# Score sweeps of a two-layer graph attention: tiles handed over in pairs

**Profiler page.** One profiled execution on the slowest core, in us unless ns is written; L12 is line 12 of the kernel. 1 busy time (PEld: TensorE's weight loads), 2 busy tenths in 40 slices (PEclk: granted clock), 3 DMA queues, 4 the chain that ended last, 5 costly groups with the idle time before them and its releaser, 6 DMA issues.

```text
span 5692.2 us, 74772 instructions
## 1 busy us (share of the span) xinstructions
PE 2944.2 (52%) x16751; PEld 2075.4 (36%) x16761; DVE 3043.3 (53%) x5706; ACT 958.8 (17%) x3580; POOL 3763.9 (66%) x4244
## 2 busy tenths in 40 slices
PE   3443344443333473044448776588897655544334
PEld 2333244433332463044433332233355433443333
DVE  9888622222223488133338888888516656881111
ACT  1121000000000100000014554477500000550000
POOL 1788777767777777777747775477416775007775
PEclk9975555555555555566559998799998776776666
DMA  1202111121112383133334444122128998551122
GB/s 57 67 23 56 50 48 48 48 43 26 26 26 20 47 114 54 27 81 82 79 62 124 129 129 124 33 59 59 35 83 275 337 329 289 192 174 50 51 51 51
DMA packets 292230, 520.81 MB, mean 91 GB/s; under 512 B 88170, under 2 KB 161120, under 8 KB 285408
## 3 DMA queue, kind: packets, MB, share of 16 engines
q1 hardware_dynamic: 166440, 284.29, 17.7%
q0 software_dynamic: 125728, 235.82, 16.8%
HBM read 418.05 MB, written 101.80 MB: 91 GB/s over the span
## 4 chain that ended last, share of the span: by engine, by line
POOL 47%; issue 29%; DVE 10%; PE 7%; ACT 2%; DVEq 2%; DMA 1%; POOLq 1%; ACTq 0%; SPq 0%; PEldq 0%
POOL work L714 32%; POOL rec_by_dst L674 6%; POOL rec_by_src L674 4%; PE ps L2049 3%; POOL acc L714 3%; DVE acc L1359 2%; POOL idx_slot L708 1%; ACT work L1686 1%; PE ps L2036 1%; PE ps L1855 1%; PE ps L2107 1%; DVE work L848 1%; DVE work L897 1%; DVE work L953 1%; DVEq L399 0%
## 5 line engine op out<-in xcount | busy, mean ns | idle before, releaser
L1790 PE MATMUL ps<-work 128*128 128x128 f32 (+1 forms) x2496 | 657.9, 446 | 704.4 <-DMA work<-t_v,idx_slot 367.1
L714 POOL DMA_INDIRECT work<-t_v,idx_slot x832 | 843.7, 1014 | 240.1 <-issue 221.5
L714 POOL DMA_INDIRECT work<-t_h,idx_slot x832 | 808.9, 972 | 240.1 <-issue 222.0
L1790 PEld LDWEIGHTS ps<-work 128*128 128x128 f32 x2496 | 586.9, 330 | 752.0 <-issue 728.0
L953 DVE TENSOR_TENSOR work<-rec_d,iota_f 128x1024 f32<-128x1024 f32 (+1 forms) x208 | 254.1, 1222 | 618.9 <-PE ps L1790 443.7
L953 DVE TENSOR_TENSOR work<-rec_s,iota_f 128x1024 bf16<-128x1024 f32 x104 | 127.4, 1225 | 802.7 <-PE ps L1790 802.1
L674 POOL DMA_INDIRECT rec_by_src<-sc_rec_s,sc_idx x392 | 420.4, 1072 | 113.3 <-issue 104.3
L714 POOL DMA_INDIRECT work<-t_xl,idx_slot x416 | 409.6, 985 | 120.1 <-issue 111.0
L674 POOL DMA_INDIRECT rec_by_dst<-sc_rec_d,sc_idx x392 | 403.0, 1028 | 113.3 <-issue 104.6
L2015 PE MATMUL ps<-big,work 128*128 x832 | 390.8, 613 | 133.8 <-DVE work L1303 129.0
L2036 PE MATMUL ps<-work 128*128 128x512 f32 x832 | 389.5, 608 | 79.7 <-DVE work L1347 54.5
(11 more groups left out here) (393 smaller groups left out, 6121.1 us busy)
## 6 DMA issues: line engine op xcount, KB each, us to landing
work<-rows_of_v_by_position SPq DMA_DIRECT2D x52, 1024.0 KB
work<-relT_by_dst SPq DMA_DIRECT2D x156, 256.0 KB
rows_of_h_by_position<-work SPq DMA_DIRECT2D x52, 512.0 KB
work<-rows_of_h_by_position SPq DMA_DIRECT2D x52, 512.0 KB
rows_of_v_by_position<-work SPq DMA_DIRECT2D x26, 1024.0 KB
rows_of_v_by_position<-acc SPq DMA_DIRECT2D x26, 1024.0 KB
work<-t_v,idx_slot POOLq DMA_INDIRECT x832
work<-relT_by_src SPq DMA_DIRECT2D x52, 256.0 KB
```

What stands on the lines that cost most here:

```text
L714: nc.gpsimd.indirect_dma_start(to, None, table, bass.IndirectOffsetOnAxis(ap=idx_slot[:, h * HU + k:h * HU + k + 1], axis=0)).then_inc(s_g ...
L1790: ins = M.matmul(psum_blocks[:, ds(b, 1), 0:width], oh[:, s, :], ring[:, h * HU + k, 0:width].unsqueeze(1), start=False, stop=False)
```

**Timings so far.**

| | before |
|---|---|
| time, median of 3 runs | 5691.22 us (5689.79 to 5694.01) |
| profiled execution, own time | 5693.92 us |
| its span | 5692.2 us |
| busy: TensorE | 2944.2 us (52%) |
| busy: VectorE (DVE) | 3043.3 us (53%) |
| busy: ScalarE (ACT) | 958.8 us (17%) |
| busy: GpSimd (POOL) | 3763.9 us (66%) |
| chain that ended last | POOL 47%, issue 29%, DVE 10%, PE 7% |

**Task.**

```python
def transformer_conv(x, src, dst, Wq, bq, Wk, bk, Wv, bv, Ws, bs, H, C, concat):
    q = (x @ Wq + bq).reshape(n, H, C)
    k = (x @ Wk + bk).reshape(n, H, C)
    v = (x @ Wv + bv).reshape(n, H, C)
    alpha = jnp.einsum('ehc,ehc->eh', q[dst], k[src]) / jnp.sqrt(jnp.float32(C))
    amax = jax.ops.segment_max(alpha, dst, num_segments=n)
    p = jnp.exp(alpha - amax[dst])
    denom = jax.ops.segment_sum(p, dst, num_segments=n) + 1e-16
    out = jax.ops.segment_sum(p[:, :, None] * v[src], dst, num_segments=n)
    ...
h = transformer_conv(x, src, dst, Wq1, bq1, ..., 4, 128, True)
h = jax.nn.relu(h)
out = transformer_conv(h, src, dst, Wq2, bq2, ..., 2, 128, False)
```

**Change tried.** In both sweeps a pair of tiles takes the place of a tile as the unit of every signal. TensorE makes two products into two neighbouring banks and signals once; VectorE multiplies both tiles in one instruction and sums both in one; ScalarE (L2A) signals after the sums of two tiles. The PSUM banks and the slots of `prod` stay four, so two pairs are under way where there were four tiles. The next half's one-hots are made after the second pair's product and the first pair's sum, where they were made after the fourth tile's product and the third tile's sum.

```diff
+    PAIRS = HU // 2
...
+        def two(banks, j):
+            return banks[:, 2 * (j % 2):2 * (j % 2) + 2, :]
...
@@ scores_l2a
-                def total(k):
-                    dve.wait_ge(sig("L2A", "_multiplied"), m * HU + k + 5)
-                    V.tensor_reduce(aS[:, s * HU + k, 0:2], prod[:, k % 4, 0:2 * P].rearrange("p (h c) -> p h c", h=2), AX,
+                def total(j):
+                    dve.wait_ge(sig("L2A", "_multiplied"), m * PAIRS + j + 3)
+                    V.tensor_reduce(aS[:, s * HU + 2 * j:s * HU + 2 * j + 2, 0:2], two(prod, j)[:, :, 0:2 * P].rearrange("p k (h c) -> p k h c", h=2), AX,
                                     ALU.add).then_inc(sig("L2A", "_reduced"), 1)
...
-                for k in range(HU):
...
-                    V.tensor_tensor(prod[:, k % 4, :].rearrange("p (h c) -> p h c", h=4), q, g, ALU.mult).then_inc(sig("L2A", "_multiplied"), 1)
-                    if k > 0:
-                        total(k - 1)
-                    if k == 3 and nxt:
+                for j in range(PAIRS):
...
+                    V.tensor_tensor(two(prod, j).rearrange("p k (h c) -> p k h c", h=4), q, g, ALU.mult).then_inc(sig("L2A", "_multiplied"), 1)
+                    if j > 0:
+                        total(j - 1)
+                    if j == 1 and nxt:
                         one_hots_l2a(*nxt)
...
@@ scores_l2d
-                for k in range(HU):
-                    dve.wait_ge(sig("L2D", "_q"), m * HU + k + 1)
-                    q = ps[:, k % 4, 0:2 * P]
-                    V.tensor_tensor(q, q, kv_slots(h)[:, k, 0:256], ALU.mult).then_inc(sig("L2D", "_multiplied"), 1)
-                    if k > 0:
-                        total(k - 1)
-                    if k == 3 and nxt:
+                for j in range(PAIRS):
+                    dve.wait_ge(sig("L2D", "_q"), m * PAIRS + j + 1)
+                    q = two(ps, j)[:, :, 0:2 * P]
+                    V.tensor_tensor(q, q, kv_slots(h)[:, 2 * j:2 * j + 2, 0:256], ALU.mult).then_inc(sig("L2D", "_multiplied"), 1)
+                    if j > 0:
+                        total(j - 1)
+                    if j == 1 and nxt:
                         one_hots_l2d(*nxt)
...
@@ sum_heads (ScalarE)
-                for k in range(HU):
-                    act.wait_ge(sig("L2A", "_multiplied"), m * HU + k + 5)
-                    for hd in (2, 3):
...
+                for j in range(PAIRS):
+                    act.wait_ge(sig("L2A", "_multiplied"), m * PAIRS + j + 3)
+                    for k in (2 * j, 2 * j + 1):
+                        for hd in (2, 3):
...
                     ins.then_inc(ph("L2A_summed"), 1)
...
@@ queries_l2d (TensorE; queries_l2a alike, but waiting for _multiplied)
-                for k in range(HU):
-                    pe.wait_ge(sig("L2D", "_reduced"), m * HU + k + 1)
-                    last = M.matmul(ps[:, k % 4, 0:256].unsqueeze(1), ohT[:, s, k * P:(k + 1) * P], q2[:, ds(blocks[k], 1), :],
-                                    start=True, stop=True)
+                for j in range(PAIRS):
+                    pe.wait_ge(sig("L2D", "_reduced"), m * PAIRS + j + 1)
+                    for k in (2 * j, 2 * j + 1):
+                        last = M.matmul(ps[:, k % 4, 0:256].unsqueeze(1), ohT[:, s, k * P:(k + 1) * P], q2[:, ds(blocks[k], 1), :],
+                                        start=True, stop=True)
                     last.then_inc(sig("L2D", "_q"), 1)
```

More of the change, by code:

```diff
@@ L1294, in total @@
                                     ALU.add).then_inc(sig("L2A", "_reduced"), 1)
                 dve.wait_ge(s_gath[h], gathered("L2A", i))
-                for k in range(HU):
[L1298 to L1302, removed]
-                    V.tensor_tensor(prod[:, k % 4, :].rearrange("p (h c) -> p h c", h=4), q, g, ALU.mult).then_inc(sig("L2A", "_multiplied"), 1)
-                    if k > 0:
-                        total(k - 1)
-                    if k == 3 and nxt:
+                for j in range(PAIRS):
+                    dve.wait_ge(sig("L2A", "_q"), m * PAIRS + j + 1)
+                    q = two(ps, j).rearrange("p k (h c) -> p k h c", h=4)
+                    g = ring[:, h * HU + 2 * j:h * HU + 2 * j + 2, :].unsqueeze(2).to_broadcast([P, 2, 4, F])
+                    dve.wait_ge(ph("L2A_summed"), m * PAIRS + j + 1)
+                    dve.wait_ge(sig("L2A", "_reduced"), m * PAIRS + j + 1)
+                    V.tensor_tensor(two(prod, j).rearrange("p k (h c) -> p k h c", h=4), q, g, ALU.mult).then_inc(sig("L2A", "_multiplied"), 1)
+                    if j > 0:
+                        total(j - 1)
+                    if j == 1 and nxt:
@@ L1307, in scores_l2a @@
                         one_hots_l2a(*nxt)
-                total(HU - 1)
+                total(PAIRS - 1)
                 dve.sem_inc(ph("ring_free"), 1)
                 pl = looked_up("L2A", i, h)
-                dve.wait_ge(ph("L2A_summed"), m * HU + HU + 4)
-                dve.wait_ge(sig("L2A", "_reduced"), m * HU + HU + 4)
+                dve.wait_ge(ph("L2A_summed"), m * PAIRS + PAIRS + 2)
+                dve.wait_ge(sig("L2A", "_reduced"), m * PAIRS + PAIRS + 2)
                 V.tensor_tensor(alpha[:, tiles_of(i, h), :], aS[:, sl, :], pl, ALU.add).then_inc(sig("L2A", "_scored"), 1)
@@ L1411, in scores_l2d, with total @@
                 sl = slice(s * HU, (s + 1) * HU)
-                def total(k):
-                    dve.wait_ge(sig("L2D", "_multiplied"), m * HU + k + 5)
-                    V.tensor_reduce(aS[:, s * HU + k, 0:2], ps[:, k % 4, 0:2 * P].rearrange("p (h c) -> p h c", h=2), AX,
+                def total(j):
+                    dve.wait_ge(sig("L2D", "_multiplied"), m * PAIRS + j + 3)
+                    V.tensor_reduce(aS[:, s * HU + 2 * j:s * HU + 2 * j + 2, 0:2], two(ps, j)[:, :, 0:2 * P].rearrange("p k (h c) -> p k h c", h=2), AX,
                                     ALU.add).then_inc(sig("L2D", "_reduced"), 1)
                 dve.wait_ge(s_gath[h], gathered("L2D", i))
-                for k in range(HU):
-                    dve.wait_ge(sig("L2D", "_q"), m * HU + k + 1)
-                    q = ps[:, k % 4, 0:2 * P]
-                    V.tensor_tensor(q, q, kv_slots(h)[:, k, 0:256], ALU.mult).then_inc(sig("L2D", "_multiplied"), 1)
-                    if k > 0:
-                        total(k - 1)
-                    if k == 3 and nxt:
+                for j in range(PAIRS):
[5 more added lines that the diff above has]
+                    if j == 1 and nxt:
                         one_hots_l2d(*nxt)
-                total(HU - 1)
+                total(PAIRS - 1)
                 dve.sem_inc(ph("ring_free"), 1)
-                dve.wait_ge(sig("L2D", "_reduced"), m * HU + HU + 4)
+                dve.wait_ge(sig("L2D", "_reduced"), m * PAIRS + PAIRS + 2)
                 V.tensor_copy(alpha[:, tiles_of(i, h), 0:2], aS[:, sl, 0:2]).then_inc(sig("L2D", "_scored"), 1)
@@ L1629, in sum_heads @@
                 act.wait_ge(sig("L2A", "_scored"), m + 1)
-                for k in range(HU):
-                    act.wait_ge(sig("L2A", "_multiplied"), m * HU + k + 5)
-                    for hd in (2, 3):
-                        q = prod[:, k % 4, hd * P:(hd + 1) * P]
-                        ins = A.activation(q, q, ACT.Copy, accum_out=aS[:, s * HU + k, hd:hd + 1])
+                for j in range(PAIRS):
+                    act.wait_ge(sig("L2A", "_multiplied"), m * PAIRS + j + 3)
+                    for k in (2 * j, 2 * j + 1):
+                        for hd in (2, 3):
+                            q = prod[:, k % 4, hd * P:(hd + 1) * P]
+                            ins = A.activation(q, q, ACT.Copy, accum_out=aS[:, s * HU + k, hd:hd + 1])
                     ins.then_inc(ph("L2A_summed"), 1)
@@ L2003, in _ @@
             pe.sem_inc(sig("L2A", "_looked"), 2)
-            pe.sem_inc(ph("L2A_summed"), 4)
-            pe.sem_inc(sig("L2A", "_multiplied"), 4)
-            pe.sem_inc(sig("L2A", "_reduced"), 4)
+            pe.sem_inc(ph("L2A_summed"), 2)
+            pe.sem_inc(sig("L2A", "_multiplied"), 2)
+            pe.sem_inc(sig("L2A", "_reduced"), 2)
             def queries_l2a(i, h):
@@ L2012, in queries_l2a @@
                 pe.wait_ge(ph("rel_used"), rel_rounds["L2A"] * G * S4 + m + 3)
-                for k in range(HU):
-                    pe.wait_ge(sig("L2A", "_multiplied"), m * HU + k + 1)
-                    M.matmul(ps[:, k % 4, :].unsqueeze(1), ohT[:, s, k * P:(k + 1) * P], big[:, ds(blocks[k], 1), :],
-                             start=True, stop=True).then_inc(sig("L2A", "_q"), 1)
+                for j in range(PAIRS):
+                    pe.wait_ge(sig("L2A", "_multiplied"), m * PAIRS + j + 1)
+                    for k in (2 * j, 2 * j + 1):
+                        last = M.matmul(ps[:, k % 4, :].unsqueeze(1), ohT[:, s, k * P:(k + 1) * P], big[:, ds(blocks[k], 1), :],
+                                        start=True, stop=True)
```

(12 more changed lines are left out.)

**Outcome.** Slower: a run takes 2.5% more time than it did.

| | before | after |
|---|---|---|
| time, median | 5690.93 us (8 runs) | 5831.84 us (8 runs; 5825.81 to 5836.6) |
| ratio | | 1.0247, 95% interval 1.0236 to 1.0258 |
| profiled execution, own time | 5693.92 us | 5832.1 us |
| its span | 5692.2 us | 5830.4 us |

What follows compares the result with a forecast made beforehand. The prediction took GpSimd's fetches to bound both sweeps, leaving only the sweep ends to change: -0.5 us in L2A and +1 us in L2D. 5691.2 + 0.5 gave about 5691 us, range 5683 to 5699 us.

Steps and rivals of the forecast that it cites:

- GpSimd's fetches set the pace before: In both sweeps GpSimd sets the pace: 1.26 us a tile, 10.1 us a half in L2A, the same in L2D.
- a loop was seen: In L2D the product of pair j+1 needs TensorE's two matmuls, which need the sum of pair j-1; some 1 us wait.
- its price: In L2D, waits for TensorE before the third and fourth pairs: together under 1 us a half more.
- the slack: In L2D VectorE's wait for fetched rows, about 2.0 us a half, was to hold the added waits.
- Wrong by sign: L2A: In L2A VectorE saves some 0.5 us a half, which only lengthens its fetch wait; -0.5 us at the sweep's end.
- The strongest way to a slower end: Wider VectorE instructions double the excess of GpSimd's fetches, 832 x 28 ns: 5714 us; chance of over 0.2% slower 0.07.

**Why the prediction was wrong.**

The forecast was 5691 us (5683 to 5699), no change with a chance of 0.86; measured were 5831.84 us, a ratio of 1.0247 (1.0236 to 1.0258). Of the 138.2 us that the span grew, 132.6 lie in L2D, the score sweep of the second attention.

**The main cause.** The changed kernel has two pairs of PSUM banks in L2D, and VectorE sums a pair only after it has multiplied the next one. TensorE's matmuls for the pair after wait for that sum, and VectorE's next product waits for those matmuls. So matmuls (2.07 us a pair at TensorE's lower clock), product (0.7 us) and sum (0.7 us) follow one another: 3.54 us for a pair within a half. A half of eight tiles took 12.5 us on average, where GpSimd's fetches need 10.0 us. With the sum moved ahead of the next product, and nothing else, the kernel took 5703.73 us and L2D went from 648.9 to 516.5 us. With four pairs under way instead of two, and VectorE's order as changed, it took 5698.16 us and L2D 514.7 us. The wide instructions were the same in both, so their width is not the cause.

**Right: GpSimd's fetches set the pace before.** They needed 10.0 us a half, and GpSimd waited for a free slot only twice, 22.7 us at L2D's start and 0.3 us later. In the two kernels with an open loop they set the pace again. One reading was off without effect: a half's slots were said to be free three halves before they are needed, and the trace before shows two. VectorE began its last product from one half's slots at 4565.50 us, and GpSimd fetched into them again from 4585.30.

**Right, as far as it went: a loop was seen.** The prediction said that the product of pair j+1 needs two tiles of matmuls, which need the sum of pair j-1, the instruction just before.

**Wrong: its price.** The prediction put a wait of some 1 us before the fourth pair and a short one before the third, together under 1 us more a half. This is the step that failed, in three ways. First, the matmul's 631 ns was taken for a tile, some 1.3 us for a pair. The row counted 832 of them for 416 tiles, so each tile leaves two, and a pair costs 2.07 us at the lower clock. Secondly, only the waits before the third and the fourth pair were counted. The first two pairs of a half were given none, though their banks are freed by the last two sums of the half before and TensorE's own turn from half to half took 2.2 us on average; in one half read closely, the first product waited 2.09 us for TensorE. VectorE's waits for TensorE rose from 63.6 us in 500 us to 317.6 us in 620 us, from 1.3 to some 6.4 us a half. Thirdly, the clock was left as it was.

**Wrong: the slack.** VectorE's wait for fetches, 2.0 us a half on average, was held against the added wait. It was real, but the price was 5 us a half, not under 1.

**Missed: TensorE's clock feeds back.** As the loop made TensorE wait after every pair, its granted clock in L2D fell from 0.76 to 0.56, and each wait for it grew. An extra product after every pair, whose result nobody reads, raised it to 0.90 and made the kernel 67 us faster than the changed one (5764.92 us); where the clock was at its upper level, 2.4 GHz, a half took 10.4 to 10.6 us in the middle of the sweep. Behind the last fetch of the sweep, where the loop runs alone, a half took 9.1 us at the upper level with these extra products and 12.3 us at the lower level without them, against 10.0 us of fetches. So most of the loss needed the closed loop and the lower clock together, and a late start of TensorE in each half, some 0.8 us on average, came on top; its cause stays open. The loop comes first: with it open, L2D was at 514.7 us with a clock of 0.72. No kernel held a steady full clock in the closed loop: with the extra product after three pairs of four the clock was 0.78 and the kernel took 5818.11 us, as first products of a half stood at the lower level. The Trainium skill, "TensorE: Matmul & The Clock Gate", under "Loop structure matters more than you think", holds that the nest of loops decides whether matmuls stay at the fast clock and shows as the bad case a long wait for a DMA before the matmul of every turn. This trace agrees that the loop decides: here the waits are for VectorE, 1.47 us before each of the later pairs of a half, and the clock was 0.56.

**Wrong by sign: L2A.** Its VectorE was to get 0.5 us faster at the end and nothing else. The pairs in L2A alone cost 9.1 us (5702.1 us, ratio 1.0016, 1.0006 to 1.0025). The strongest way to a slower end that the prediction named was GpSimd's fetches disturbed by VectorE's wider instructions. The trace shows the fetches disturbed, at a smaller scale, but beside VectorE's one-hots, whose width is unchanged: the fetches' mean rose from 972 to 983 ns, and the copy of the next indices, once a half, from 0.20 to 0.28 us. Over 416 fetches and 52 copies that is some 8.7 us, about the 7.8 us by which the fetches of the sweep took longer. Timeline of L2A, before:

```profile
3267.61 0.20 POOL L708 COPY idx_slot<-rec_d 128x8 int32 x1
3267.71 1.14 DVE L1091 TENSOR_SCALAR work<-work,pidx 128x1024 bf16<-128x1024 bf16 x2
3267.97 1.06 POOL L714 DMA_INDIRECT work<-t_h,idx_slot  x1 [0.16 <-POOL idx_slot L708]
```

and after:

```profile
3262.86 1.20 DVE L1095 TENSOR_SCALAR work<-work,pidx 128x1024 bf16<-128x1024 bf16 x2
3263.17 0.28 POOL L712 COPY idx_slot<-rec_d 128x8 int32 x1
3263.61 1.29 POOL L718 DMA_INDIRECT work<-t_h,idx_slot  x1 [0.16 <-POOL idx_slot L712]
```

The pairs make VectorE reach the one-hots earlier within a half, so that they begin ahead of GpSimd's index copy, not behind it. The half's length is set by GpSimd itself, so the overlap recurs in the same place in one half after the other (the copy's median over the sweep is 0.28 us). That the one-hots do this was read from the overlap and not tried by moving them. The Trainium skill, "SBUF — State Buffer", under "Who interferes with whom", says that VectorE in its two-port modes, which tensor_scalar can enter, and GpSimd take a shared pair of ports in turn; the trace is in line with it, as this fetch takes 1.29 us, where it took 1.06 before and an undisturbed one takes 0.94. No run here shows which mode the one-hots ran in.

**What to carry to other kernels.**

Before the unit of a hand-over is doubled, count what is under way: with a fixed number of buffers, half as many units are under way. Where a consumer frees a unit only after its first step on the next one, two units leave none for the producer to work ahead on. Then follow one buffer round (who fills it, who uses it, who frees it, and what stands ahead of the freeing in that engine's program) and add the durations; that sum, not the shortened instructions, is to be held against the pace of the stage. Take TensorE's part of it at the lower clock if the loop makes it wait, and divide the count of a matmul row by the number of tiles before using its mean.

**What the hardware showed that was not expected.**

- One float32 product of 128 x 256 left two matmul records (832 for 416 tiles). Two such products took 2.07 us at the lower clock and 1.12 us at the upper one, so the row's median of 631 ns is no tile's time.
- Useless work made a kernel faster: half as many products again in L2D took it from 648.9 to 577.0 us, with the clock from 0.56 to 0.90.
- The closed loop alone, behind the sweep's last fetch, took 9.1 us a half at the upper level, with extra products in it, and 12.3 us at the lower level without them. The 10.0 us of the fetches lie between the two.
- The mean clock of a stretch was a poor guide: at 0.78 L2D took 635.4 us with the loop closed, at 0.72 it took 514.7 us with the loop open, and with the loop closed the same product took 1.12 us late in a half and 2.07 us at its start.
- A disturbance between VectorE and GpSimd can settle: in L2A the index copy took 0.28 us instead of 0.20, and GpSimd's fetches of the sweep took 541.3 us from first to last instead of 533.5.
